# A table-lookup chunk moved from the attention heads into the expert pass, and two reorderings in a two-layer transformer kernel

**Profiler page.** One profiled execution on the slowest core, in us unless ns is written; L12 is line 12 of the kernel. 1 busy time (PEld: TensorE's weight loads), 2 busy tenths in 40 slices (PEclk: granted clock), 3 DMA queues, 4 the chain that ended last, 5 costly groups with the idle time before them and its releaser, 6 DMA issues. The chain is left out here.

```text
span 2210.8 us, 37553 instructions
## 1 busy us (share of the span) xinstructions
PE 2132.2 (96%) x13008; PEld 1859.2 (84%) x13008; DVE 1711.8 (77%) x4432; ACT 1274.0 (58%) x3487; POOL 543.1 (25%) x523
## 2 busy tenths in 40 slices
PE   6899999979999999999999999999999999999997
PEld 5677676858788899889989988998998998899887
DVE  7898987887768877786876777677677768767675
ACT  5644443126636666666665766566666656656662
POOL 0313231420115323212311321331141222122120
PEclk9999999999999999999999999999999999999999
DMA  9001010426522112111211211211121121111100
GB/s 297 1 1 55 22 46 14 180 97 205 174 86 63 39 58 82 44 39 63 72 39 39 91 44 39 71 64 39 39 96 39 39 81 54 39 47 59 39 20 20
DMA packets 88554, 145.80 MB, mean 66 GB/s; under 512 B 8368, under 2 KB 55856, under 8 KB 88368
## 3 DMA queue, kind: packets, MB, share of 16 engines
q1 hardware_dynamic: 67904, 112.73, 15.9%
q0 software_dynamic: 6144, 16.79, 2.2%
q10 hardware_dynamic: 14320, 13.90, 1.8%
HBM read 105.63 MB, written 37.75 MB: 65 GB/s over the span
## 5 line engine op out<-in xcount | busy, mean ns | idle before, releaser
L971 ACT ACTIVATE pr<-bank,negmax 128x128 f32<-128x128 f32 (+3 forms) x512 | 263.1, 526 | 204.2 <-DVE negmax L1521 204.2
L611 POOL TENSOR_TENSOR wo_low<-wraw_o,wo_high 128x256 fp32r<-128x256 f32 x128 | 95.2, 744 | 1109.2 <-ACT wo_high L663 1109.2
L1089 DVE TENSOR_TENSOR p_low<-bank,p_high 128x512 fp32r<-128x512 f32 (+2 forms) x384 | 190.3, 551 | 112.7 <-ACT p_high L663 112.0
L663 ACT ACTIVATE p_high<-bank 128x512 fp32r<-128x512 f32 (+2 forms) x384 | 177.8, 497 | 150.1 <-PE bank L2046 150.1
L1521 DVE CUSTOM_DVE_ANT_0 bank<-bank,causal 128x128 f32<-128x128 f32 (+3 forms) x512 | 234.8, 521 | 1.1 <-PE bank L1686 1.1
L1548 DVE SCALAR_TENSOR_TENSOR xs<-bank,rinv,xs 128x256 f32<-128x256 f32 x512 | 211.7, 475 | 1.2 <-PE bank L1686 1.2
L1684 PE MATMUL bank<-h_high,wqk_high 128*128 128x512 f32 x512 | 202.6, 396 | 0.0
L1685 PE MATMUL bank<-h_low,wqk_high 128*128 128x512 f32 x512 | 202.4, 395 | 0.0
L1686 PE MATMUL bank<-h_high,wqk_low 128*128 128x512 f32 x512 | 202.2, 395 | 0.0
L601 POOL TENSOR_TENSOR wqk_low<-wraw,wqk_high 128x512 fp32r<-128x512 f32 x128 | 167.5, 1309 | 80.6 <-ACT wqk_high L663 80.6
L1089 DVE TENSOR_TENSOR z_low<-bank,z_high 128x512 fp32r<-128x512 f32 x128 | 88.4, 690 | 127.5 <-ACT z_high L663 127.1
(11 more groups left out here) (319 smaller groups left out, 6341.4 us busy)
## 6 DMA issues: line engine op xcount, KB each, us to landing
wraw<-in_wpair SPq DMA_DIRECT2D x64, 512.0 KB, 4.0
wraw<-in_wpair SPq DMA_DIRECT2D x64, 256.0 KB, 4.4
wraw_o<-in_wpair SPq DMA_DIRECT2D x64, 256.0 KB, 2.5
tokens_by_expert<-zero SPq DMA_DIRECT2D x10, 1024.0 KB, 11.2
xt<-tokens_by_expert SPq DMA_DIRECT2D x40, 256.0 KB, 3.2
expert_results<-ey ACTq DMA_DIRECT2D x40, 256.0 KB, 3.6
wres<-in_wexp SPq DMA_DIRECT2D x1, 6144.0 KB, 19.5
xs<-x_between_stages SPq DMA_DIRECT2D x8, 512.0 KB, 4.5
```

The lines of the kernel that those rows point to most:

```text
L611: pool.tensor_tensor(wo2[e][1][:], wraw_o[r][:, e, :], wo2[e][0][:].bitcast(F32), ALU.subtract).then_inc(s_wo, 1)
L663: sc.activation(dst, src, ACT.Copy, scale=scale).then_inc(done, 1)
L971: ins = sc.activation(pr[:, i, 0:(i + 1) * P], score(i), ACT.Exp, scale=-1.0, bias=negmax[:, i:i + 1], accum_out=rsum[:, i:i + 1])
L1089: v.tensor_tensor(at(parts[1]), src, high_, ALU.subtract).then_inc(done, 1)
```

**Old kernel.**

| | before |
|---|---|
| median of 3 runs | 2213.76 us (2209.87 to 2214.07) |
| profiled execution | 2212.52 us, its span 2210.8 us |
| PE busy in the span | 2132.2 us (96%) |
| DVE busy | 1711.8 us (77%) |
| ACT busy | 1274.0 us (58%) |
| pass, 580 to 600 us: PE, DVE busy | 20.00, 14.59 us |
| heads, 700 to 725 us: PE, DVE busy | 23.65, 23.29 us of 25 |
| heads, 725 to 750 us: PE, DVE busy | 22.47, 24.86 us of 25 |

**Task.**

```python
x = x + rotary_scan_attention(layernorm(x))      # layer 0: convolutions of q, k, v; angles; a scan; gates; rms
x = x + moe(layernorm(x))                        # 16 routed experts (top 2) and 2 shared ones
x = x + causal_attention(layernorm(x), W_K, W_Q, W_V, W_O)    # layer 1: 16 heads of 128, 512 positions
x = x + ghost_ffn(layernorm(x))                  # layer 1: weights from a table

def ghost_linear(x, idx, lut):                   # lut has 16 floats
    return jnp.einsum('bsh,oh->bso', x, lut[idx])
h = silu(ghost_linear(x, gate_idx, lut)) * ghost_linear(x, up_idx, lut)
out = ghost_linear(h, down_idx, lut)
# in layer 0, per channel: theta = conv(h @ Wq) * inv_freq, psi = conv(h @ Wk) * inv_freq, taps of 4 positions
```

**Modification.** It does three things. The last chunk's entries are no longer a special case with buffers of its own (`fidx_late`, `equal_late`): all 128 entries are made by the same code, spread evenly over the tiles of the pass, and its weights are split into high and low parts in head 7 and not in head 9. The convolution of the angle is split into its query half and its key half, and for row group 1 the query half stands between the reciprocal roots (`rms`) and the gating (`gated`) on DVE; ACT's first tap for it stands ahead of `spread_rms`. And in head 5 of a batch, ACT rounds the third norm's turned input behind the head's weights and not ahead of them.

```diff
-INDEX_LOADS = (0, 1, 7, 13, 21)
-LATE_CHUNK = NB - 1
-LATE_PART_HEAD = 9
+INDEX_LOADS = (0, 1, 7, 13, 20, 27)
...
             stored(sp)
-            sp.dma_start(fidx_late, fidx[LATE_CHUNK, :, :]).then_inc(s_fidx[LATE_CHUNK % 2], 16)
...
# GpSimd, heads
-                if g < LATE_CHUNK:
+                if g < FFN_PARTS:
                     low_ffn_weights(g)
-                if g == LATE_PART_HEAD:
-                    low_ffn_weights(LATE_CHUNK)
...
# ScalarE, layer 0
                 gates(y, (11,))
+                tap_angle(y, 1)
                 spread_rms(x)
                 sin_cos(y, 0)
-                tap_angle(y, 1)
...
# ScalarE, heads
-                if b > 0 and h == H_TURN3:
-                    layer_norm_high(3, b - 1, f2, 6)
...
                 if g + 2 < NG:
                     high_qk_weights(g + 2)
+                if b > 0 and h == H_TURN3:
+                    layer_norm_high(3, b - 1, f2, 6)
...
# VectorE, layer 0
+            def conv_angle_q(u, r):
+                n = RT * u + r
+                a = ang[n % 2][:]
                 v.wait_ge(s_ft, 9 * u + 3 * r + 1)
                 conv_rest(a, bank[0], r, 0, s_cb[0], n + 1)
+
+            def conv_angle_k(u, r):
...
                 rms(x)
+                conv_angle_q(y, 1)
                 for r in range(RT):
                     gated(x, r)
-                conv_angle(y, 1)
+                conv_angle_k(y, 1)
                 conv_value(y, 1)
...
# VectorE, pass
             for t in range(NTILE):
                 tile_product(t)
-                unpack_to(early + (t + 1) * (LATE_CHUNK * LUTN - LATE_ENTRIES - early) // NTILE)
-            unpack_to(LATE_CHUNK * LUTN)
+                unpack_to(early + (t + 1) * (NB * LUTN - LATE_ENTRIES - early) // NTILE)
+            unpack_to(NB * LUTN)
...
# VectorE, heads
-                if g < LUTN // 2:
-                    unpack_to(LATE_CHUNK * LUTN + 2 * g + 1)
                 if g + 1 < NG:
                     low_q(g + 1)
...
-                if g < LUTN // 2:
-                    unpack_to(LATE_CHUNK * LUTN + 2 * g + 2)
```

More of the change, by code:

```diff
@@ L228, in two_layer_program @@
         rinv = sb("rinv", [P, NT])
[L229 to L233, removed]
+        fsg = [sb(f"fsg{i}", [P, T]) for i in range(2)]
+        ft = [sb(f"ft{i}", [P, T]) for i in range(2)]
         wraw = [sb(f"wraw{i}", [P, 6 * D]) for i in range(2)]
@@ L944, in high_ffn_weights @@
             def high_ffn_weights(n):
-                if n in (0, LATE_CHUNK):
-                    sc.wait_ge(s_lut, (LATE_CHUNK + n // LATE_CHUNK) * LUTN)
+                if n == 0:
+                    sc.wait_ge(s_lut, NB * LUTN)
                 high(fw2[0][:, n * FC:(n + 1) * FC], fws[:, n * FC:(n + 1) * FC], s_fwh)
@@ L1027, in head @@
                     high_v_weights(g // 2 + 2)
-                if g < LATE_CHUNK:
+                if g < FFN_PARTS:
                     high_ffn_weights(g)
-                if g == LATE_PART_HEAD:
-                    high_ffn_weights(LATE_CHUNK)
                 high_z(g)
@@ L1137, in conv_angle @@
             def conv_angle(u, r):
+                conv_angle_q(u, r)
+                conv_angle_k(u, r)
+            def conv_angle_q(u, r):
                 n = RT * u + r
@@ L1309, in unpack_index @@
                 v.tensor_copy(fidx_bf[c % 2][:], fidxs[:, c, :]).then_inc(s_lidx, 1)
[L1311 to L1315, removed]
             def unpack_equal(c, e):
                 n = c * LUTN + e
[L1319 to L1325, removed]
+                v.wait_ge(s_lidx, c + 1)
+                if n >= 2:
                     v.wait_ge(s_lut, n - 1)
-                v.tensor_scalar(equal_of(n), index_of(c), float(e), None, ALU.is_equal).then_inc(s_leq, 1)
+                v.tensor_scalar(equal[n % 2][:], fidx_bf[c % 2][:], float(e), None, ALU.is_equal).then_inc(s_leq, 1)
             def unpack_add(c, e):
@@ L1333, in unpack_add @@
                 if e == 0:
-                    v.tensor_scalar(dst, equal_of(n), luts[:, e:e + 1], None, ALU.mult).then_inc(s_lut, 1)
+                    v.tensor_scalar(dst, equal[n % 2][:], luts[:, e:e + 1], None, ALU.mult).then_inc(s_lut, 1)
                 else:
                     v.wait_ge(s_lut, n)
-                    v.scalar_tensor_tensor(dst, equal_of(n), luts[:, e:e + 1], dst, ALU.mult, ALU.add
+                    v.scalar_tensor_tensor(dst, equal[n % 2][:], luts[:, e:e + 1], dst, ALU.mult, ALU.add
                                            ).then_inc(s_lut, 1)
@@ L1344, in unpack_to @@
                     c, e = divmod(n, LUTN)
-                    if e == 0 and c < LATE_CHUNK:
+                    if e == 0:
                         unpack_index(c)
```

**Effect.** About level: a run takes 0.35% less time than it did.

The changed kernel takes 2206.15 us (median of 11 runs, 2203.2 to 2209.03), the kernel before 2214.07 us (11 runs, 2209.86 to 2216.48). The ratio is 0.9965, with a 95% interval of 0.9957 to 0.9973: 7.9 us less, a gain clear of the noise. The profiled execution took 2205.25 us.

What follows compares the result with a forecast made beforehand. TensorE was taken to bound the heads and nearly all of the expert pass, VectorE only the first eight heads. 2213.8 - 9.2 + 1.0 - 0.5 - 0.3 = 2204.8 us; predicted 2205 us, 2200 to 2210.5 in 8 of 10 cases.

Steps and rivals of the forecast that it cites:

- Heads 0 to 7: Attention heads: without table entries seven heads fall to 10.31 us each, giving 8.5 us, the first head 0.7: 9.2 us gained.
- The pass: Expert pass: sixteen added entries, 17.3 us of VectorE, mostly fit; thirteen of 80 tiles get two; 1 us lost.
- the strongest rival: Expert pass has no slack for a second entry, TensorE stands for all 17.3 us added: 2221.9 us; slower given 0.05.
- Layer 0: Query half, 2.3 us, fills VectorE's 3.45 us wait but becomes a wait before the second residual addition; 0.5 us gained.
- The third norm: The third norm's new place on ScalarE, behind the head's weights, is worth 0.3 us gained.

**Why the prediction was right in its direction and size, and where its terms were off.**

The main cause, stated outright: before the change VectorE made two table entries in each of heads 0 to 7, ahead of the low part of z that TensorE's output product needs, and TensorE stood still for them. Moving all entries to the expert pass shortened the seven heads from head 0's output addition to head 7's from 80.7 to 74.8 us, in the changed kernel and equally with the table change alone, and the way from the pass to head 0's output addition by 1.0 us. A gain of 8.8 us was forecast, to 2205 us, and 7.9 us were measured, to 2206.15 us. The main mechanism was right, but that the number is so near is in part luck: all four terms behind it were mis-sized, three of them by about 2 us, and the misses partly cancel.

- **Heads 0 to 7, forecast 9.2 us; the traces show 7.0 us.** The step that was off is the price of a head without entries: it was taken as 10.31 us from a head of the second batch. Of the odd heads two things were missed. In the steady state they take 10.46 us. And in the first batch ScalarE also rounds a piece of the FFN weights in each head, 0.65 us, which in odd heads comes on top of the v weights' rounding and holds back z, so that they take 10.96 us. The timeline of the changed kernel in such a head:

```profile
724.97 0.63 ACT L655 ACTIVATE wv_high<-wraw 128x512 fp32r<-128x512 f32 x1
...
725.49 0.66 ACT L655 ACTIVATE fw_high<-fws 128x544 fp32r<-128x544 f32 x1
...
726.03 0.59 ACT L655 ACTIVATE z_high<-bank 128x512 fp32r<-128x512 f32 x1
...
726.66 0.69 DVE L1079 TENSOR_TENSOR z_low<-bank,z_high 128x512 fp32r<-128x512 f32 x1 [1.95 <-ACT z_high L655]
...
727.45 0.36 PE L1668 MATMUL bank<-wo_high,z_high 128*128 128x256 f32 x1 [0.28 <-issue]
```

  z's product is ready on PE about 725.4, but ScalarE reaches it at 726.03, VectorE waits 1.95 us for it, and the output product begins late. With the FFN piece put behind z alone, the odd heads took 10.46 us and the seven 72.7 us. Behind the entries stood a second holder of the same z, and it set the new floor.

  That ScalarE takes its work strictly in order, ready or not, is what the Trainium skill says in "PSUM — Partial Sum Buffer", "Engine vs sequencer instructions": the queues of ScalarE, VectorE and GpSimd are strict FIFO. These rows agree: z waits behind 0.66 us of a rounding that nobody needs yet.

- **The pass, forecast 1.0 us lost; the traces show 2.9 us.** The forecast had a tile with two entries put the next product 0.65 us late, within a slack of about 0.8 us. That held: behind such tiles the turn-back still began at least 0.46 us after the start of its product, which takes 0.29 us. What was missed is TensorE's own read of the expert numbers, which took 0.94 to 0.97 us in place of 0.33 at three places that follow such a tile, and each time TensorE's next turn-back came 0.8 to 1.0 us late. From its ninth product to the last the pass took 124.4 to 124.6 us in three traces with the table change and 121.6 to 121.7 us in three without it. The whole pass, 135.2 and 137.1 us in the traces before and after, shows less: its first eight tiles took 1.1 us longer in the trace before, where TensorE's granted clock stood at 0.51 of full speed from 490 to 492 us, against 1.00 after. With 15 of the 16 moved entries left out the kernel took 2205.89 us, 0.3 us less than with them and uncertain by about 3 us; so the pass absorbs most of their 16.2 us, and the strongest rival, which had TensorE stand for all that is added and 2221.9 us, is refuted.

- **Layer 0, forecast 0.5 us gained; the traces show 0.9 us, the times can't tell.** The reason given was right: the query half fills the gap ahead of the gating, and VectorE then waits 1.89 us for TensorE ahead of the second residual addition, while TensorE was busy for all of 215 to 240 us. Of the 2.3 us that the query half takes, 1.89 us come back as that wait, but about 0.25 us remains up to that addition and 0.25 to 0.4 us per unit up to the first scan of the next one, near the 0.2 us forecast. With this part alone the kernel took 2213.79 us, a ratio of 1.0000 (0.9991 to 1.0009), which holds both nothing and 0.9 us.

- **The third norm, forecast 0.3 us gained; the traces show 2.2 us.** Before the change TensorE waited 0.3 us for the low part of z in one head of each of seven batches. The forecast entered 0.3 us once for all of them. With this part alone the stretch behind head 7 took 1414.65 us in place of 1416.90, all seven waits gone; the whole run's ratio, 0.9994 (0.9985 to 1.0003), is too wide to show it.

- **Not forecast: 0.5 us in head 9,** where the last piece of the FFN weights was split before; that head went from 11.00 to 10.46 us.

The sum from the traces is -1.0 - 6.0 in the heads, -2.8 behind them (the norm and head 9), +2.9 in the pass and -0.9 in layer 0 behind its gatings, -7.8 us in all; the medians differ by 7.9 us, with an interval from about 6 to 9.5 us. The forecast had 2.2 us too much in the heads and 1.9 too little loss in the pass, against 1.9 too little for the norm, 0.5 for head 9 and 0.4 for layer 0. Two stretches of the executions can't be compared directly and are left out: the start of the pass, and layer 0 as a whole, whose last scan starts between 412.9 and 417.5 us over seven profiled kernels that differ there in two versions only.

Why an entry was so dear in the heads, the tile view of the weights `fws` in the kernel before shows (least/median/most ns, first and last start), for the 15 multiply-adds made in the heads:

```profile
L1337 DVE SCALAR_TENSOR_TENSOR fws<-ft,luts,fws x15: 784/1137/1758, 670.1 to 750.8; 128x544 f32<-128x544 f32 x15
```

In the pass the same operation has a median of 785 ns and never takes over 827, and it never begins there while a subtraction of GpSimd's runs. In the heads the 15 fall in two groups without exception: the 8 that begin while GpSimd subtracts take 1.14 to 1.76 us, and the 7 that don't take 0.78 us. The one of 1.76 us, from 739.19 on, overlaps GpSimd's subtraction for the FFN weights, which runs from 738.82 to 740.37. The least is the same 0.78 us in both places, so the width of the operands isn't the reason. The Trainium skill's "SBUF — State Buffer", "Who interferes with whom", has a VectorE instruction with two SBUF inputs contend with a GpSimd instruction that reads SBUF, and these rows agree with it; no run here took GpSimd's work away, so the trace shows how the two go together, and the cause is argued.

What stays open: why the read of the expert numbers takes three times as long at those three tiles. The same three are slow in all three traces of the changed table code, but nine other tiles with two entries are not followed by a slow read, the changed kernel's read at 492.9 took 0.35 us though VectorE had no gap there either, and with 15 entries left out one read took 0.75 us; no run isolated the cause. And the medians of the three parts run alone lie 3.2, 1.6 and 0.4 us below the kernel before, each uncertain by about 2 us. Their sum of about 5 us is less than the 7.9 us of the whole, a difference within their joint uncertainty.

**What to carry to other kernels.**

When work is taken from in front of a result that another engine waits for, look at who else stands in front of the same result: the floor is set by the next holder, and the price of a "clean" step must be read from a step with the same other work in it, not from the cleanest one. A wait of 0.3 us that recurs in every batch was worth more (2.2 us) than filling a wait of 3.45 us per unit with 2.3 us of work, of which the next wait took 1.89 us straight back (0.9 us won in three units). And a low-priority piece in an in-order queue belongs behind the operation that another engine waits for, which took one moved line here.

**What the runs showed of the hardware.**

- TensorE's read of four numbers from SBUF into registers takes 0.33 to 0.37 us for most of 20 reads and 0.94 to 1.11 us for some, two of them in the kernel before and five after the change. The two that both kernels share run beside a subtraction of GpSimd's; the other three do not. The profile puts the wait down to VectorE's product, which was done more than 1 us earlier.
- VectorE's multiply-add with both tensors in SBUF (128x544) took 0.78 us in all 7 cases in which it began beside no subtraction of GpSimd's in the heads, and 1.14 to 1.76 us in all 8 in which it did.
- The granted clock of TensorE in layer 0 dips at different places in different executions of nearly the same program. From 212 to 214 us it stood at 0.51 of full speed in the changed kernel's trace and at 1.00 in that of the kernel before. The stretch up to the gating of unit 1 took 11.7 us at full clock with either order and 14.3 to 14.7 us with dips in it, so that a single pair of traces can show 3 us there that no median shows.
